# Two attention layers on one core: the last phase in halves of the queries, its first half's closing chain inside it, and row maxima seven slots ahead

## The chip, the cores and the metric

One core of one Trainium2 chip runs the whole program in one launch. The metric is the device time of one execution in microseconds (us). Engines: PE is TensorE (matmul), PEld its weight loads, DVE VectorE, ACT ScalarE, POOL GpSimd, SP the queue that issues the DMAs.

## What is computed

Four sequences (batches) of 512 tokens with 128 channels pass two blocks of attention and feed-forward, everything behind a layer norm and with a residual. Cut to what matters:

```python
x = x + latent_attention(layernorm(x))     # layer 0: 16 heads, causal softmax
x = x + ffn_int4_lora(layernorm(x))        # one 128x128 product and a low-rank one
x = x + circulant_attention(layernorm(x))  # layer 1: 16 heads of 8, softmax without a mask
h = square(relu(layernorm(x) @ W_fc.T))    # 512 features
y = h @ W_proj.T
mem = 0
for _ in range(5):                         # spiking neuron, five steps
    reset = mem > 1
    mem = 0.9 * mem + y - reset
    count += (mem > 1)
x = x + count / 5
```

The softmax subtracts each row's maximum. The result is in float32; scores are products of bf16 parts that together carry float32.

## The kernel before

The attention of one layer for one batch is a *phase*; eight phases run one after the other in the order `PHASES` (line 48): three batches of layer 0, batch 0 of layer 1, the last batch of layer 0, then batches 1 to 3 of layer 1. A phase has 16 *slots*: four groups of four heads, and in each group four blocks of 128 keys. In slot s, PE computes the scores of four heads for that key block against the queries (`score_tile`, "E" fills, keys on the partitions), ACT takes their exponentials into `probs` (`exp_tile`), and one slot later PE multiplies them with v (`times_v`), adding to `heads_bank` over two groups (eight slots). In layer 1 a score tile is one head by 512 queries; in the causal layer the later key blocks have fewer queries, and two heads share a tile (`TILES`).

The row maxima have to be known before the scores: a second set of score matmuls ("M" fills, queries on the partitions, `score_unit`) runs `LEAD` = 6 slots ahead; DVE reduces each unit (`reduce_unit`, L1101). When a group's last unit is done, DVE splits its 4 x 4 maxima into two bf16 parts (`split_max`, L1108 and L1110), PE transposes them (`turn_max`), ACT copies them (`take_max`), and SP writes them by two DMAs into a row of `q_stack` (`load_max_rows`), so that the score matmul itself subtracts the maximum. `MAX_AT` = 2.5 puts this in the middle of the third slot of the group before.

The order on every engine is written out by `order_of(slot)`: fills at even fractions of a slot, the product with v of the slot before at 0.55, every eighth slot `take_heads` (ACT, copy of `heads_bank`) and one slot later `turn_heads` (PE) and `divide_heads` (DVE), and the *side steps*, whose slots are listed by hand in `SIDE_AT`. All engines work through the same list, each strictly in order, with semaphores between them. ACT reads a ring of four PSUM banks, DVE one of three, in the order of use (`ACT_ORDER`, `DVE_ORDER`); PE waits for the use four (three) before.

Side chains: "q" and "m" make the inputs of the two attention layers, "e" is what follows layer 1: heads turned, `out` product, norm, second transposes, four feed-forward chunks (`fc`: PE, then relu and square on ACT), two `drive` products of half the tokens (L840), then on DVE `decay` and `fire` for steps 2 to 5, each with a `spike` on POOL, and `count` (20 matmuls against the identity, L848) with the result on DVE and its store by SP. The chain of batches 0 to 2 runs within a later phase; that of batch 2 lies in the last phase, at slots 114.9 to 127.6 (the last phase is slots 112 to 127). Its drives stand at 121.4 and 121.8, its count at 127.6.

The last batch has no later phase. Its chain is `TAIL`: behind the last slot, in two halves of the tokens (h = 0 and 1), interleaved by hand, with products into an idle bank (`IDLE_PRODUCTS`, L903) between the steps. There the odd chunks' relu and square are on DVE and the even ones' on ACT.

Of the kernel before, what the change touches and what calls it, by code (L numbers as in the profile page):

```python
# [11 lines left out]
P = 128  # L12
# [3 lines left out]
GROUP = 4  # L16
# [34 lines left out]
LEAD = 6  # L51
# [16 lines left out]

def layer_of(slot):
    return PHASES[slot // PHASE_SLOTS][0]  # L70
# [6 lines left out]
def units_of(slot):  # L77
    return UNITS[layer_of(slot)][slot % BLOCKS]


def tiles_of(slot):
    return TILES[layer_of(slot)][slot % BLOCKS]

# [5 lines left out]
ALL_GROUPS = SLOTS // BLOCKS  # L89
# [14 lines left out]
def pairs_of(slot):  # L104
    tiles = [("E", slot, t) for t in range(len(tiles_of(slot)))]
    ahead = slot + LEAD
    units = [("M", ahead, u) for u in range(len(units_of(ahead)))] if ahead < SLOTS else []
    rounds = len(tiles) // 2
    out = []
    for k in range(rounds):  # L110
# [18 lines left out]
TAIL = ([(step, h) for step in ("heads", "turn", "out", "scale", "turn2") for h in range(2)]  # L129
        + [(f"chunk{f}", 0) for f in range(CHUNKS)]  # L130
        + [("chunk0", 1), ("chunk1", 1), ("drive", 0), ("chunk2", 1), ("decay2", 0), ("spike1", 0), ("fire2", 0),
           ("chunk3", 1), ("drive", 1)]
        + [(step, 0) for step in SPIKES[3:-1]] + [(step, 1) for step in SPIKES[:4]] + [("count", 0)]
        + [(step, 1) for step in SPIKES[4:]])

IDLE_PRODUCTS = {("heads", 1): 2, ("turn", 0): 1, ("turn", 1): 1, ("out", 0): 2, ("out", 1): 9, ("turn2", 0): 2, ("turn2", 1): 2}
# [28 lines left out]
for _n in range(BATCHES - 1):  # L165
    _from = PHASE_SLOTS * (PHASES.index((1, _n)) + 1) + (8 if _n == 0 else 0)
    SIDE_AT[("e", _n)] = {_k: _v + _from for _k, _v in E_STEPS.items()}


PV_AT, MAX_AT, HEADS_AT, TAKE_HEADS_AT = 0.55, 2.5, 1.5, 0.5  # L170
# [12 lines left out]

def order_of(slot):

    group, at = divmod(slot, BLOCKS)
# [4 lines left out]
    if group > 0 and group % 2 == 0:  # L191
        if at == int(TAKE_HEADS_AT):
            out.append((TAKE_HEADS_AT % 1, ("take_heads", group // 2 - 1)))
        if at == int(HEADS_AT):
            out.append((HEADS_AT % 1, ("heads", group // 2 - 1)))
    if at == int(MAX_AT) and group + 1 < ALL_GROUPS:
        out.append((MAX_AT % 1, ("max", group + 1)))
# [12 lines left out]
def enter(kind, what):  # L210
# [7 lines left out]
    elif kind == "side":  # L218
        chain, step, n = what
# [15 lines left out]
for _step, _h in TAIL:  # L235
    enter("side", ("t", _step, _h))
# [34 lines left out]
def build_program(nc, x_in, w_dq, w_uq, w_dkv, w_uk, w_uv, w_o, ffn_w, ffn_bias, ffn_a, ffn_b,  # L271
                  wq_c, wq_b, wk_c, wk_b, wv_c, wv_b, wo_c, wo_b, w_fc, w_proj, out):
    with ExitStack() as ctx:
# [109 lines left out]
        hidden_odd_ready, tail_heads, tail_result = sem("hidden_odd_ready"), sem("tail_heads"), sem("tail_result")  # L383
# [1167 lines left out]
```

## Time and profile before

| | us |
|---|---|
| median of 3 runs (466.43 to 467.29) | 467.2 |
| the profiled execution, whole | 470.79 |
| its span | 469.0 |
| granted TensorE clock over the span, of full speed | 0.937 |
| PE busy | 404.6 (86%) |
| DVE busy | 362.3 (77%) |
| ACT busy | 293.0 (62%) |
| POOL busy | 152.4 (33%) |

Where the phases lie in the profile: the first scores start at 40.3 us, the last phase (slots 112 to 127) runs from 388.8 to 442.15, and the closing chain from there to 469.0. A busy PE is not PE at its peak, since the ends of its pipelined matmuls are modelled; a wait for several semaphores is put down to the one that came last. Each engine's idle time counts only where it is on the chain that ends last.

### The profile page before, as it was taken

Reading aid. Unit: us, or ns where it says so; the run is one execution under the profiler, and the core shown is the slowest. Engines: PE = TensorE matmul, PEld = TensorE weight load, DVE = VectorE, ACT = ScalarE, POOL = GpSimd, SP = SyncE. Lnnn points to the kernel's source line nnn. Section 1 sums busy time; section 2 is a strip of 40 time slices with the busy share of each in tenths; the row PEclk is TensorE's granted clock in tenths of the full one; section 3 lists DMA queues with packets and bytes.
Section 4 is the critical chain, followed back from the end, with each engine's and each line's share of the span. In section 5 each row is a group of like instructions: output and inputs, shape, how many; then the busy total and the mean of one; then the engine's idle time right before and its main releaser. Section 6 shows DMA issues by size and latency. Waiting matters only on the chain.

```text
span 469.0 us, 9143 instructions
## 1 busy us (share of the span) xinstructions
PE 404.6 (86%) x3394; PEld 165.1 (35%) x3395; DVE 362.3 (77%) x799; ACT 293.0 (62%) x621; POOL 152.4 (33%) x189
## 2 busy tenths in 40 slices
PE   4758989998988899999888997889999879998993
PEld 2423544554534331234443341222322312223361
DVE  5376896787698989966887669788996798967266
ACT  2413667675856577797565775458779566796630
POOL 7602233323535252013224416422230230205225
PEclk9865999998999899999997998689999999999996
DMA  3664311330141022103110211200311000000000
GB/s 94 104 121 107 88 48 47 93 82 2 24 115 36 3 63 74 36 1 80 36 36 2 51 31 34 58 1 2 80 35 36 1 3 22 2 1 2 22 1 23
DMA packets 25280, 19.91 MB, mean 42 GB/s; under 512 B 4418, under 2 KB 24532, under 8 KB 25236
## 3 DMA queue, kind: packets, MB, share of 16 engines
q1 hardware_dynamic: 24276, 16.97, 15.4%
q0 software_dynamic: 960, 2.36, 1.9%
q8 instruction: 27, 0.44, 0.4%
q14 instruction: 17, 0.14, 0.1%
HBM read 3.59 MB, written 1.05 MB: 10 GB/s over the span
## 4 chain that ended last, share of the span: by engine, by line
PE 50%; DVE 30%; ACT 10%; issue 5%; POOL 4%; DMA 2%; POOLq 0%; SPq 0%; DVEq 0%; ACTq 0%
DVE row_max L1101 19%; PE heads_bank L1007 15%; PE bank_dve L945 9%; ACT probs L1366 6%; PE bank_act L919 5%; PE bank_act L810 3%; PE bank_act L840 2%; PE bank_dve L779 2%; PE bank_act L774 2%; PE bank_dve L960 2%; PE bank_act L832 2%; PE bank_dve L990 2%; PE bank_act L960 1%; PE bank_act L983 1%; DVE membrane L1211 1%
## 5 line engine op out<-in xcount | busy, mean ns | idle before, releaser
L1101 DVE TENSOR_REDUCE row_max<-bank_dve 128x1 f32<-128x512 f32 (+2 forms) x448 | 268.0, 646 | 60.1 <-PE bank_dve L960 29.3
L1366 ACT ACTIVATE probs<-bank_act 128x512 f32<-128x512 f32 (+1 forms) x448 | 224.8, 575 | 91.9 <-PE bank_act L960 45.0
L945 PE MATMUL bank_dve<-k_stack,q_stack 62*128 62x512 bf16 (+3 forms) x512 | 152.2, 361 | 29.5 <-DVE row_max L1101 22.8
L919 PE MATMUL bank_act<-q_stack,k_stack 64*128 64x512 bf16 (+3 forms) x512 | 131.6, 353 | 3.2 <-DMA q_stack<-max_rows 1.3
L1007 PE MATMUL heads_bank<-probs,v_ones 128*18 128x512 f32 (+3 forms) x1024 | 120.7, 542 | 0.5 <-ACT probs L1366 0.2
L945 PEld LDWEIGHTS bank_dve<-k_stack,q_stack 62*128 62x128 bf16 x512 | 39.7, 95 | 168.1 <-DVE row_max L1101 141.3
L960 PE MATMUL bank_dve<-mask_qk,pick 64*128 64x64 bf16 (+1 forms) x384 | 43.4, 207 | 0.0
L919 PEld LDWEIGHTS bank_act<-q_stack,k_stack 64*128 64x128 bf16 x512 | 34.8, 95 | 21.9 <-ACT probs L1366 10.5
L960 PE MATMUL bank_act<-mask_kq,pick 64*128 64x64 bf16 (+1 forms) x384 | 41.5, 204 | 0.0
L960 PEld LDWEIGHTS bank_dve<-mask_qk,pick 64*128 64x128 bf16 x384 | 32.0, 100 | 5.9 <-issue 1.5
L960 PEld LDWEIGHTS bank_act<-mask_kq,pick 64*128 64x128 bf16 x384 | 29.9, 98 | 8.0 <-issue 1.4
L663 POOL TENSOR_TENSOR rest<-full_q,parts_q 128x512 f32<-128x512 f32 x6 | 6.9, 1156 | 70.0 <-ACT full_q L1413 51.6
L1007 PEld LDWEIGHTS heads_bank<-probs,v_ones 128*18 128x18 f32 x1024 | 18.0, 97 | 25.7 <-issue 10.3
L712 POOL TENSOR_SCALAR spikes<-membrane 128x512 bf16<-128x512 f32 x12 | 19.2, 1605 | 10.1 <-DVE membrane L1211 10.0
L1375 ACT COPY max_rows<-bank_act 32x128 bf16<-32x128 bf16 x32 | 8.1, 252 | 21.9 <-PE bank_act L983 21.9
L709 POOL TENSOR_SCALAR spikes<-drive 128x512 bf16<-128x512 f32 x3 | 4.9, 1636 | 51.0 <-ACT drive L1357 51.0
L587 POOL TENSOR_SCALAR var_eps_m<-mean_var_m 128x4 f32<-128x4 f32 x8 | 1.8, 229 | 55.1 <-DVE mean_var_m L1133 55.1
L587 POOL TENSOR_SCALAR var_eps_e<-mean_var_e 128x4 f32<-128x4 f32 x3 | 0.6, 198 | 42.5 <-DVE mean_var_e L1133 42.5
L840 PE MATMUL bank_act<-hidden,proj_t 128*128 128x256 f32 x48 | 11.9, 390 | 2.7 <-ACT hidden L1430 2.7
L832 PE MATMUL bank_act<-normed_t_e,fc_t 128*128 128x512 f32 x24 | 13.5, 645 | 0.0
L990 PE MATMUL bank_dve<-ident,heads_t 128*128 128x128 f32 x60 | 9.8, 286 | 3.0 <-DVE row_max L1101 2.6
L983 PE MATMUL bank_act<-ident_bf,max_parts 128*32 128x128 bf16 x32 | 7.3, 229 | 5.0 <-DVE max_parts L1110 3.5
(230 smaller groups left out, 457.9 us busy)
## 6 DMA issues: line engine op xcount, KB each, us to landing
k_stack<-parts_k SPq DMA_DIRECT2D x36, 128.0 KB, 2.9
q_stack<-parts_q SPq DMA_DIRECT2D x36, 128.0 KB, 2.4
x_normed<-in_L_attn_x_dram SPq DMA_DIRECT2D x4, 256.0 KB, 4.3
x_added<-in_L_attn_x_dram SPq DMA_DIRECT2D x4, 256.0 KB, 3.3
q_stack<-max_rows SPq DMA_DIRECT2D x64, 4.0 KB
k_stack<-minus_ones SPq DMA_DIRECT2D x6, 128.0 KB, 3.4
q_stack<-parts_q SPq DMA_DIRECT2D x12, 64.0 KB, 3.4
k_stack<-parts_k POOLq DMA_DIRECT2D x12, 64.0 KB, 2.9
```

Source lines behind the costliest of these rows:

```text
L712: pool.tensor_scalar(spikes[:, k - 1, :], membranes[k % 2][:], -THRESHOLD, None, ALU.is_lt).then_inc(spike_ready, 1)
L810: pe.matmul(bank[:], w[:], normed_t["q" if l == 0 else "m2"][:], start=True, stop=True).then_inc(act_full, 1)
L832: pe.matmul(bank[:], fc_t[:, f * P:(f + 1) * P], normed_t["e"][:], start=True, stop=True).then_inc(act_full, 1)
L840: last = pe.matmul(bank[:, 0:TOKENS // 2], proj_t[:, f, :], hidden[:, f, cols], start=(f == 0), stop=(f == CHUNKS - 1))
L919: return pe.matmul(bank_of(("E", slot, t))[:, k * width:(k + 1) * width], k_stack[n][lo:lo + ROWS, pair, kb * P:(kb + 1) * P], q_stack[n][ ...
L945: return pe.matmul(bank_of(("M", slot, u))[:, k * width:(k + 1) * width], q_stack[n][lo:lo + MAX_ROW, pair, qb * P:(qb + 1) * P], k_stack[ ...
L960: return pe.matmul(to[:, :, begin:begin + HALF], weights, triangle.rearrange("p (o q) -> p o q", o=1).to_broadcast([HALF, heads_here, HALF ...
L983: pe.transpose(bank[0:32, 0:P // 2].bitcast(BF16), max_parts[group % 2][:].rearrange("p a t c -> p (a t c)"), ident_bf[:]).then_inc(act_fu ...
L990: last = pe.transpose(bank[:, b * P:(b + 1) * P], heads_t[couple % 2][:, b * P:(b + 1) * P], ident[:])
L1007: last = pe.matmul(heads_bank[32 * j:32 * j + V_COLS, first:TOKENS], v_ones[n][:, kb * COUPLES + g2, gp, j, :], probs[slot % P_RING][:, be ...
L1101: dve.tensor_reduce(to, scores, AX_X, ALU.max).then_inc(dve_read, 1)
L1366: act.activation(probs[slot % P_RING][:, begin:begin + len(js) * width], act_bank(use)[:, 0:len(js) * width], ACT.Exp).then_inc(act_read, 1)
```

## The change

- The last phase (`LAST` = slot 112 on) is cut by halves of the queries instead of blocks of keys: eight *rounds* of two slots. Rounds 0 to 3 do the four groups of heads for queries 0 to 255, rounds 4 to 7 for queries 256 to 511. A slot covers two key blocks; a tile is two heads by 256 queries (`BY_HALF`), again 512 columns, four tiles a slot. `times_v` does two sets of four matmuls of 256 columns per slot instead of one set of four of 512. Heads are taken, turned and divided per half, every four slots.
- The maxima follow the rounds: in the last phase a split, a transpose, a copy and two DMAs for every two slots, eight instead of four; a round's maxima are turned 3.8 slots ahead of it.
- `LEAD` 6 becomes 7 for the whole kernel; `MAX_AT` is now counted from the round's last unit: for the earlier phases slot 1.7 of the group before instead of 2.5. The opening ahead of slot 0 has seven slots of maxima.
- The first half's closing chain moves into slots 122.5 to 127.76 (`TAIL_AT`), up to its fourth spike; its last steps and the second half's whole chain form the new end (`END_AT`), where batch 2's count now stands too. With the two drives of batch 2 now at 124.02 and 124.42, its decays follow from 124.78.
- The tail has tiles and semaphores of its own (older tiles that are free by then), so that it can run beside batch 2's chain. Idle products stay for the second half only.

```diff
-LEAD = 6
+LEAD = 7
+LAST = SLOTS - PHASE_SLOTS
+LAST_ROUND = LAST // BLOCKS
+ROUNDS = LAST_ROUND + 2 * GROUPS
+HALF_QUERIES = TOKENS // 2
+def first_slot(r):
+    return r * BLOCKS if r < LAST_ROUND else LAST + 2 * (r - LAST_ROUND)
+def queries_half(r):
+    return (r - LAST_ROUND) // GROUPS if r >= LAST_ROUND else None
...
 def tiles_of(slot):
+    if slot >= LAST:
+        return BY_HALF + BY_HALF
     return TILES[layer_of(slot)][slot % BLOCKS]
+def keys_of(slot, t):
+    return 2 * at_of(slot) + t // 2 if slot >= LAST else slot % BLOCKS
...
-TAIL = ([(step, h) for step in ("heads", "turn", "out", "scale", "turn2") for h in range(2)]
...
+TAIL_AT = {"turn": 122.50, "out": 123.30, "scale": 124.30, "turn2": 124.78, "chunk0": 125.26, "chunk1": 125.40, "chunk2": 125.60, "chunk3": 125.74, "drive": 127.28, "decay2": 127.28, "spike1": 127.28, "fire2": 127.28, "decay3": 127.28, "spike2": 127.28, "fire3": 127.28, "decay4": 127.28, "spike3": 127.28, "fire4": 127.28, "decay5": 127.76, "spike4": 127.76}
+END_AT = {0: {"fire5": 0.27, "spike5": 2.30, "count": 3.05},
+ 1: {"heads": 0.00, "turn": 1.00, "out": 2.00, "scale": 3.00, "turn2": 4.00, "chunk0": 5.00, "chunk1": 5.10, "chunk2": 5.20, "chunk3": 5.30, "drive": 7.00, "decay2": 8.00, "spike1": 8.00, "fire2": 8.10, "decay3": 9.00, "spike2": 9.00, "fire3": 9.10, "decay4": 10.00, "spike3": 10.00, "fire4": 10.10, "decay5": 11.00, "spike4": 11.00, "fire5": 11.10, "spike5": 12.00, "count": 13.00},
+ 2: {"count": 0.73}}
+IDLE_PRODUCTS = {("heads", 1): 2, ("turn", 1): 2, ("out", 1): 9, ("turn2", 1): 2}
...
+SIDE_AT[("e", BATCHES - 2)] = {"turn": 114.99, "out": 115.99, "turn2": 118.29, "fc0": 119.29, "fc1": 119.94, "fc2": 120.44, "fc3": 120.94, "drive0": 124.02, "drive1": 124.42, "decay2": 124.78, "spike1": 125.12, "fire2": 125.12, "decay3": 125.12, "spike2": 125.12, "fire3": 125.12, "decay4": 125.12, "spike3": 125.12, "fire4": 125.12, "decay5": 125.35, "spike4": 125.35, "fire5": 126.13, "spike5": 126.78}
-PV_AT, MAX_AT, HEADS_AT, TAKE_HEADS_AT = 0.55, 2.5, 1.5, 0.5
+PV_AT, MAX_AT, HEADS_AT, TAKE_HEADS_AT = 0.55, 0.7, 1.5, 0.5
...
+    for r in range(1, ROUNDS):
+        position = first_slot(r + 1) - LEAD + MAX_AT + (0.5 if r >= LAST_ROUND else 0)
+        at[int(position)].append((position % 1, r))
...
+                blocks = sorted({keys_of(slot, t) for t in range(len(tiles_of(slot)))})
+                for kb in blocks:
+                    first, _ = queries(slot, kb)
+                    for j in range(GROUP):
+                        t = next(t for t, js in enumerate(tiles_of(slot)) if j in js and keys_of(slot, t) == kb)
+                        begin, width = prob_at(slot, t, j)
+                        last = pe.matmul(heads_bank[32 * j:32 * j + V_COLS, first:first + width],
```

## Rows read from the trace of the kernel before

**Rows 1.** Page, busy time of each engine.

```profile
PE 404.6 (86%) x3394; PEld 165.1 (35%) x3395; DVE 362.3 (77%) x799; ACT 293.0 (62%) x621; POOL 152.4 (33%) x189
```

**Rows 2.** Windows by stage: the last phase, and the tail behind it (busy us, instructions).

```profile
388.80:442.20 53.40, 48.70 (x314) 15.16 (x313) 37.94 (x72) 41.01 (x83) 11.88 (x9) 1.00 0.02 6
442.20:469.00 26.80, 17.23 (x90) 11.25 (x91) 16.13 (x48) 6.06 (x16) 9.41 (x12) 0.85 0.07 20
```

**Rows 3.** Timeline of DVE, last phase and tail (start, busy us, what).

```profile
389.73 4.96 DVE L1101 TENSOR_REDUCE row_max<-bank_dve 128x1 f32<-128x512 f32 x8
396.48 0.17 DVE L1110 TENSOR_TENSOR max_parts<-row_max,max_parts 128x16 bf16<-128x16 f32 x1
...
443.14 0.26 DVE L1235 RECIPROCAL inv_sum<-bank_dve 128x16 f32<-128x16 f32 x1 [1.28 <-PE bank_dve L863]
443.43 0.36 DVE L1242 TENSOR_TENSOR heads<-bank_dve,inv_sum 128x64 f32<-128x64 f32 x2
```

**Rows 4.** Timeline of PE, slots 121 to 124 of the last phase.

```profile
419.02 0.60 PE L919 MATMUL bank_act<-q_stack,k_stack 64*128 64x512 bf16 x2
...
420.99 1.97 PE L840 MATMUL bank_act<-hidden,proj_t 128*128 128x256 f32 x8 [1.15 <-ACT hidden L1430]
...
427.02 0.92 PE L919 MATMUL bank_act<-q_stack,k_stack 64*128 64x512 bf16 x4
...
432.07 0.61 PE L919 MATMUL bank_act<-q_stack,k_stack 64*128 64x512 bf16 x4 [1.02 <-DMA q_stack<-max_rows]
```

**Rows 5.** Timeline of ACT, slots 124 to 127.

```profile
432.49 7.95 ACT L1366 ACTIVATE probs<-bank_act 128x512 f32<-128x512 f32 x16 [0.89 <-PE bank_act L919]
```

**Rows 6.** Timeline of PE, products with v: 256 columns (causal phase), 512 (last phase).

```profile
101.02 0.63 PE L1007 MATMUL heads_bank<-probs,v_ones 128*18 128x256 f32 x8
101.58 0.33 PE L945 MATMUL bank_dve<-k_stack,q_stack 62*128 62x384 bf16 x1
...
436.89 1.05 PE L1007 MATMUL heads_bank<-probs,v_ones 128*18 128x512 f32 x8
437.87 1.04 PE L919 MATMUL bank_act<-q_stack,k_stack 64*128 64x512 bf16 x4
```

**Rows 7.** Chain of waits in order of time, the tail (start, us, what).

```profile
439.90 1.22 PE bank_dve L848 x20
441.12 1.03 PE heads_bank L1007 x8
...
450.15 0.41 PE bank_act L876 x2
...
450.99 0.43 PE bank_act L880 x2
...
453.58 1.74 PE bank_act L888 x8
...
455.34 0.38 ACT drive L1454
...
461.03 0.54 DVE decayed L1275
...
466.25 0.42 DVE result L1293
```

**Rows 8.** Timeline of POOL, spikes of batch 2.

```profile
429.56 6.69 POOL L712 TENSOR_SCALAR spikes<-membrane 128x512 bf16<-128x512 f32 x4
```

**Rows 9.** Timeline of PE, the first scores.

```profile
40.31 0.61 PE L919 MATMUL bank_act<-q_stack,k_stack 64*128 64x512 bf16 x2 [0.79 <-issue]
```

**Rows 10.** Windows of 5 us with the granted clock (behind POOL's column).

```profile
290.00:295.00 5.00, 3.75 (x20) 0.56 (x16) 4.79 (x17) 2.07 (x4) 2.05 (x3) 0.53 0.00 0
295.00:300.00 5.00, 5.00 (x26) 0.88 (x25) 4.06 (x7) 2.32 (x5) 3.55 (x3) 0.50 0.29 77
375.00:380.00 5.00, 3.56 (x20) 0.74 (x20) 5.00 (x9) 3.08 (x6) 2.12 (x2) 1.00 0.00 0
```

More of the change, by code:

```diff
@@ L105, in pairs_of @@
     tiles = [("E", slot, t) for t in range(len(tiles_of(slot)))]
-    ahead = slot + LEAD
-    units = [("M", ahead, u) for u in range(len(units_of(ahead)))] if ahead < SLOTS else []
+    units = units_ahead(slot)
     rounds = len(tiles) // 2
@@ L181, with end_steps, max_steps @@
 SIDE_STEPS = side_steps()
+def end_steps():
+    steps = [(at, ("tail", (step, h))) for h in range(2) for step, at in END_AT[h].items()]
+    steps += [(at, ("side", ("e", step, BATCHES - 2))) for step, at in END_AT[2].items()]
+    return [item for _, item in sorted(steps, key=lambda x: x[0])]
+END = end_steps()
+def max_steps():
+    at = {s: [] for s in range(SLOTS)}
+    for r in range(1, ROUNDS):
+        position = first_slot(r + 1) - LEAD + MAX_AT + (0.5 if r >= LAST_ROUND else 0)
+        at[int(position)].append((position % 1, r))
+    return at
+MAX_STEPS = max_steps()
 def order_of(slot):
-    group, at = divmod(slot, BLOCKS)
+    r, at = round_of(slot), at_of(slot)
     pairs = pairs_of(slot)
@@ L217, in enter @@
         DVE_ORDER.append(("heads", what))
-    elif kind == "side":
-        chain, step, n = what
+    elif kind in ("side", "tail"):
+        chain, step, n = what if kind == "side" else ("t",) + what
         if step in ACT_READS[chain]:
@@ L417, in wait_apart, with queries @@
             eng.sem_inc(waited, 1)
-        def q_blocks(l, kb):
-            first = kb * P if l == 0 else 0
+        def queries(slot, kb):
+            h = queries_half(round_of(slot))
+            if h is not None:
+                return h * HALF_QUERIES, HALF_QUERIES
+            first = kb * P if layer_of(slot) == 0 else 0
             return first, TOKENS - first
@@ L757, in _ @@
                         side(*what)
-            for step, h in TAIL:
-                tail(step, h)
+                    elif kind == "tail":
+                        tail(*what)
+            for kind, what in END:
+                (side if kind == "side" else tail)(*what)
         @block.tensor
@@ L1083, in _ @@
                         side(*what)
+                    elif kind == "tail":
+                        tail(*what)
             times_v(SLOTS - 1)
-            for step, h in TAIL:
-                tail(step, h)
+            for kind, what in END:
+                (side if kind == "side" else tail)(*what)
         @block.vector
@@ L1277, in tail @@
+                    dve.scalar_tensor_tensor(out=decayed_here[:, cols], in0=last[:, cols], scalar=sign * DECAY,
+                                             in1=drive_here[:, cols], op0=ALU.mult, op1=ALU.add).then_inc(tail_decay[h], 1)
                 elif step[:-1] == "fire":
[L1278 to L1281 removed]
@@ L1519, in _ @@
                         side(*what)
-            for step, h in TAIL:
-                tail(step, h)
+                    elif kind == "tail":
+                        tail(*what)
+            for kind, what in END:
+                (side if kind == "side" else tail)(*what)
 _INS = ['L0_attn_x', 'L0_attn_W_dq', 'L0_attn_W_uq', 'L0_attn_W_dkv', 'L0_attn_W_uk', 'L0_attn_W_uv', 'L0_attn_W_o',
```

337 lines of the change are left out of this document (173 added, 164 removed).

## The prediction

> **What bounds the kernel now.** The page's busy table comes first: TensorE (PE) is busy 86% of the span, VectorE (DVE) 77% [rows 1]. Shares mix stages, so the windows come next: in the last phase PE is busy 48.7 of 53.4 us and DVE 37.9; behind it lie 26.8 us of closing chain, PE busy 17.2, DVE 16.1, and nobody full [rows 2]. Two regimes, then. The timeline of DVE shows why the first part of the phase goes at DVE's pace: eight row maxima take 4.96 us, 0.62 each, four per slot, so 2.5 us a slot before anything else DVE does [rows 3]. PE's timeline shows the second part: slot 121 (419.02 to 427.02) takes 8.0 us because both drives of batch 2 sit in it, and slots 122 to 127 run from 427.02 to 442.15, 15.1 us [rows 4, 7]. Where no side work interferes, ScalarE (ACT) sets the pace: 16 exponentials in 7.95 us, 2.0 us a slot [rows 5]. The chain of waits then walks the tail, from the last product with v (end 442.15) to the last result (end 466.67) and its store (469.0): a latency chain over all engines, the two halves interleaved [rows 7].
>
> The profiled execution took 470.8 us (span 469.0); the median of the runs is 467.2. I sum differences against the profile and apply them to the median.
>
> **The change, part by part.**
>
> *The tail becomes one half's chain: gain.* Before, 26.85 us pass from the end of the last product (442.15) to the span's end. After, only the second half is left there. What one half needs alone: the first half's drive was copied by 455.72 [rows 7], 13.6 us after 442.15. In that, PE gave 0.8 us to the other half's second transposes (450.15, with two idle products) and 0.9 us to two of its chunks (0.43 each) before the drive (453.58): 11.8 alone. From the start of a half's decays to its result: 461.03 to 466.67, 5.64, less 0.43 for the other half's result that DVE does inside: 5.2. Store: 466.67 to 469.0, 2.3. Together 19.3. New in the way: the order at the end puts the count of batch 2 (20 matmuls, 1.22 us, which stood ahead of the last product before) and two idle products (0.43, as between 450.56 and 450.99 [rows 7]) between the second half's head transposes and its turn, where DVE's division takes 0.65 (443.14 to 443.79 [rows 3]): with the waits round it +0.9. DVE has the first half's decays ahead of that division, whose fourth firing waits for a GpSimd (POOL) spike; POOL first works off batch 2's five spikes (four in 6.69 us [rows 8]), started by a drive now three slots later. I count the division to be ready 0.8 us late, which the 0.9 covers; each further us would come on top. Tail 20.2: a gain of 6.6 (bounds 5 to 7.5).
>
> *Slots 119 to 127: loss.* Slots 119 and 120 keep their work. Slot 121 loses two drives (1.97 each, one behind a wait of 1.15 [rows 4]), its four maxima and half of its transposes; with four exponentials (2.0) and the rest of the last fc chunk it takes about 3.3: -4.7. Slots 122 to 127 gain work that PE does in order:
> 122: ACT 2.0, the turn's copy 0.38 as the drive's at 455.34 [rows 7], a max copy, an estimate of 0.25 below that: 2.6.
> 123: PE scores 0.6 (432.07 [rows 4]), product with v 1.1, out's four small matmuls, an estimate of 0.5 from the 0.41 of two transposes [rows 7]: 2.2.
> 124: scores 0.6, two drives 3.9, product 1.1, second transposes 0.4: 6.1 (rounded up; ACT starves).
> 125: ACT 2.0, a copy 0.4, relu and square of two chunks, four passes like the drive's copy (1.6): 4.0; PE 0.6 + 4 x 0.43 + 1.1 + transposes 0.3 is less.
> 126: 2.0.
> 127: scores 0.6, the drive 1.74 [rows 7], product 1.1: 3.4.
> The last product: 1.1.
> Sum 21.4 against 15.1: +6.3. Both together +1.6. The wait for the maxima's DMA (1.02 at 432.07 [rows 4]) is already out of the new sum: the maxima of the last round now leave in slot 122 for slot 126. If the 2.2 us of PE waits that the old slots had (1.15 and 1.02) come back in other places, it is +3.8.
>
> *The product with v in two halves.* Eight products of 512 columns step on after 0.98 us (436.89 to 437.87), eight of 256 after 0.56 (101.02 to 101.58) [rows 6]. A slot now does two groups of 256. I take 2 x 0.56 = 1.12, bounds 0.98 and 1.12; in the DVE-bound slots it is hidden, in 122 to 127 it is in the 1.1 above. The scores behave alike: two matmuls of 256 columns for one of 512, the same columns.
> The Trainium skill, page "TensorEngine Tiling (Array Packing)", section Tiling Modes, states: "Changing tiling mode (not just tile) drains the TensorE". By that, two groups in the same mode in a row would pay the fixed part once and take 0.98 us, and the sum would be 0.8 us lower over slots 122 to 127; no row here has two groups of 256 in a row.
>
> *More rounds, under a full DVE: loss.* Each round splits its maxima on DVE: a cast and a difference of 0.17 each, 0.35 [rows 3]. Up to slot 118 there are now seven such splits for the last phase (slots 106, 108 ... 118) instead of three (109, 113, 117): +1.4, of which two lie in the phase before, also full of DVE work. The division of heads that stood in slot 121 is halved and comes in slot 117: +0.65 [rows 3]. Nothing covers them while DVE is the bound. Four more max transposes (0.2) and copies (0.25) lie on PE and ACT, which have that room. Sum +2.05. PE is nearly as full there, so coupling may add up to 1; I take 0.3.
>
> *Maxima seven slots ahead.* The opening computes one more slot of maxima (two units) before the first scores. Today the first scores start at 40.31, 0.8 us after the last opening maxima [rows 9], waiting for the first max rows; two more units, 1.3 us of DVE, fit mostly beside that: +0.5 (bounds 0 and 1.3). In the causal phases the lead changes which scores stand beside which maxima: before, the two slots of four with most of the maxima stood beside the two lighter score slots; now one of them stands beside a heavier. The DVE sum of four slots is the same either way. I take 0; both signs are possible, and I bound it by 3 us each way, less than the clock stretch priced below. In the unmasked phases every slot has the same maxima, so the pairing doesn't change. The stack loads have one slot less before their first maxima; their issue ends some two slots ahead, so I count nothing. The max rows leave about 0.8 slot earlier within a round: waits for them elsewhere are a few tenths.
>
> **Sum.** -6.6 + 1.6 + 2.05 + 0.3 + 0.5 = -2.2. Profile 470.8 to 468.6; median 467.2 to 465.0.
>
> **Rivals.**
> - *The waits come back* (slots 121 to 127). PE goes strictly in order, and out, second transposes, chunks and the drive each stand behind a DVE, POOL or ACT step one slot earlier. If the 2.2 us of old waits return there, 467.2. For it: chunks 1 and 3 queue on DVE behind the whole decay chain of batch 2 (some 6 us after its drive); by my count chunk 3 is ready at about 17.9 us after slot 122's start, and PE wants it at about 19.0. Against: that 1 us of slack, and steps spaced half a slot or more.
> - *The clock falls: slower.* From 290.3 on the granted clock was 0.50 for some 10 us, that is 1.2 GHz (0.53 over 290 to 295, 0.50 over 295 to 300 [rows 10]); it fell while DVE was busy 4.79 of 5 us and PE 3.75. The phase before the last has a like stretch (375 to 380: DVE 5.00, PE 3.56) and kept 1.00 [rows 10]. The change puts two more splits into it and lengthens it. Should PE's share there drop enough for the clock to go to 1.2 GHz for as long as it did at 290, up to half of 10 us is lost: +5, 470. It decides against me from a loss of about 2.2, so 4.5 us of half-clocked full PE suffice. For it: the two stretches look alike and one of them fell. Against: only 0.7 us is added to some 15.
> - *The lead helps.* If the new pairing of the causal phases saves PE some of its waits for DVE's banks, or a half-clock stretch there goes, 3 us more: 462.
> - *The product pays its fixed part once*, as its 512-column form does: 0.8 us less in the slots above, and less coupling with DVE (0.3): 463.9. The rule of the Trainium skill quoted above would have it so.
>
> **Chances.** Forecast 465.0: 0.32. The product's rival 463.9: 0.15. The lead: 0.10. The waits come back, about even: 0.18. Slower, by the clock or a late division or drive: 0.25. A measurement of this kernel tells some 0.2% (0.9 us) from no change. So faster 0.57, same 0.18, slower 0.25. The range takes in the lead's gain with the lower product below (461.0) and the clock's fall above (470.0), the bounds of the lead (3) and of the tail (1.6) with them.
>
> **What would show it.** Right: the last product ends some 4 us later (less the profile's drift) and the tail behind it is 20 us instead of 26.85; slot 124 is the longest of its phase, with both drives back to back and ACT idle some 3.5 us; DVE is still full up to slot 118, with a split every second slot; the product with v steps on after 1.0 to 1.1 us. Wrong: a granted clock of 0.50 inside slots 96 to 127; PE waiting for DVE's chunk 3 before the drive; the second half's division more than 1 us behind its transposes; first scores later than 41.6; causal phases whose length moves by more than 3 us.

## The result and the profile after

The median fell from 467.09 us (20 runs) to 465.16 us (20 runs, 462.79 to 468.14): ratio 0.9956, 95% interval 0.9937 to 0.9975, so 1.9 us faster. The forecast was 465.0 us. The profiled execution took 465.58 us with a span of 463.0, 6.0 us below the span of before. Its mean granted clock of TensorE, as a share of full speed, was 0.950 against 0.937; at the price found further down (2.0 us per 0.01) that is 2.6 of the 4.1 us between 6.0 and 1.9.

Page of the changed kernel, busy time of each engine; it answers to [rows 1]:

```profile
PE 399.8 (86%) x3585; PEld 173.5 (37%) x3587; DVE 360.1 (78%) x810; ACT 295.2 (64%) x626; POOL 152.2 (33%) x189
```

Windows of the changed kernel, cut at the first exponentials of slots 112, 119 and 122 and at the end of the last product with v; they answer to [rows 2] (span, then busy us and instructions of PE, PEld, DVE, ACT, POOL; granted clock, DMA share, GB/s):

```profile
386.54:409.99 23.45, 20.53 (x217) 9.03 (x216) 22.06 (x50) 17.35 (x37) 3.35 (x4) 1.00 0.05 14
409.99:421.43 11.44, 11.08 (x90) 3.60 (x89) 6.63 (x16) 10.85 (x23) 0.00 (x0) 1.00 0.01 1
421.43:442.91 21.48, 20.48 (x198) 10.96 (x198) 12.02 (x27) 15.84 (x36) 11.31 (x9) 1.00 0.01 2
442.92:462.98 20.06, 11.89 (x79) 7.74 (x81) 10.92 (x31) 3.09 (x8) 6.79 (x9) 0.86 0.09 27
```

The tail is 20.06 us. DVE is full up to slot 118 (22.06 of 23.45), from there PE is (11.08 of 11.44, 20.48 of 21.48).

Timeline of PE in the changed kernel: a product with v in the DVE-bound part (two groups of eight), and slots 123 and 124; they answer to [rows 6] and [rows 4]:

```profile
391.36 1.06 PE L1101 MATMUL heads_bank<-probs,v_ones 128*18 128x256 f32 x16
392.35 0.39 PE L1036 MATMUL bank_dve<-k_stack,q_stack 62*128 62x512 bf16 x1
...
426.24 0.39 PE L1010 MATMUL bank_act<-q_stack,k_stack 64*128 64x256 bf16 x4
426.56 3.72 PE L934 MATMUL bank_act<-hidden,proj_t 128*128 128x256 f32 x16
...
430.53 1.06 PE L1101 MATMUL heads_bank<-probs,v_ones 128*18 128x256 f32 x16
431.52 0.44 PE L971 MATMUL bank_act<-ident,normed_m 128*128 128x128 f32 x2
431.89 0.39 PE L1010 MATMUL bank_act<-q_stack,k_stack 64*128 64x256 bf16 x4
```

Two groups of 256 columns step on in 0.99 us (391.36 to 392.35). Slot 124 takes 5.65 us (426.24 to 431.89) with both drives back to back, and is the longest slot behind the DVE-bound part. ACT is idle for 2.4 us of it, where 3.5 were expected.

Timeline of PE in the changed kernel's tail, which answers to [rows 7]:

```profile
443.50 0.41 PE L957 MATMUL bank_dve<-ident,heads_t 128*128 128x128 f32 x2 [0.58 <-ACT heads_t L1532]
443.96 0.38 PE L995 MATMUL heads_bank<-k_stack,ident_bf 128*128 128x512 bf16 x1
444.18 1.28 PE L942 MATMUL bank_dve<-ident_bf,spikes 128*128 128x128 bf16 x20
445.29 0.39 PE L962 MATMUL bank_act<-ident,heads 128*128 128x128 f32 x2
...
450.27 0.41 PE L971 MATMUL bank_act<-ident,normed_m 128*128 128x128 f32 x2 [0.85 <-DVE normed_m L1351]
...
453.90 1.03 PE L980 MATMUL bank_act<-x_biased,proj_t 128*128 128x256 f32 x4
```

And DVE there: the second half's division, its output step, and the last result, which answer to the division in [rows 3] and the result in [rows 7]:

```profile
444.13 0.25 DVE L1218 RECIPROCAL inv_sum<-bank_dve 128x16 f32<-128x16 f32 x1
444.41 0.36 DVE L1226 TENSOR_TENSOR heads<-bank_dve,inv_sum 128x64 f32<-128x64 f32 x2
...
446.95 0.42 DVE L1338 TENSOR_TENSOR x<-bank_dve,x_biased 128x256 f32<-128x256 f32 x1 [0.77 <-PE bank_dve L966]
...
460.18 0.42 DVE L1383 SCALAR_TENSOR_TENSOR x<-bank_dve,x 128x256 f32<-128x256 f32 x1 [0.54 <-PE bank_dve L989]
```

The division is done at 444.77, half a us before the turn starts at 445.29: the turn waits not for it but for batch 2's count (444.18), which stands ahead of it on PE.

### Stretches of slots

For the experiments one more thing is read from each trace: the start of the first exponential of every slot on ACT. A *stretch* is the time between two of them. It repeats to 0.02 us from one execution to the next in nearly every stretch that runs at full clock, so differences of a tenth can be told from single traces. A star marks a stretch with a part at 1.2 GHz (granted clock 0.50); starred ones are compared only with those whose part is as long, and get no sum. "Changed" is the changed kernel, the other names are those of the experiments below. Stretches of four slots, us:

```
slots      before  lead alone  max later  lead six  changed
4-7          8.91        7.83       9.78      9.19     7.83
12-15       11.66       10.68      12.70     11.66    10.68
16-19       10.30        9.69      11.59     10.30     9.69
48-51       12.20       11.67     12.59*     12.20    11.67
60-63       12.12       11.53      11.53     12.12    11.53
92-95       12.68       12.05      12.05     12.67    12.05
104-107     16.39       16.42      16.39     16.38    16.73
120-123     15.99       14.51      16.04     11.51    11.79
```

The last phase and the tail, us (slots 112 to 118, 119 to 121, 122 to the end of the last product, the tail, sum):

```
                 112-118  119-121  122-end   tail    sum
before             21.73    15.98    14.66  26.88  79.25
lead alone         22.18    15.69    13.54  26.87  78.28
lead six           22.81    11.88    21.12  20.07  75.88
changed            23.45    11.44    21.48  20.06  76.43
chain behind       23.45    11.44    16.55  27.11  78.55
changed again     24.78*    11.45    21.49  20.06
drives back       24.78*    15.70    18.51  20.00
more casts        26.02*    11.45    21.49  20.06
drives thin        23.46    11.45    19.07  20.01  73.99
groups apart       23.78    11.98    21.48  20.01  77.25
count later        23.47    11.45    21.48  19.96  76.36
both later         22.51    11.82    21.48  19.71  75.52
both later, six    22.22    12.06    21.12  19.70  75.10
```

The runs that were timed, each group beside the kernel before on one chip, max later against 467.24 on another (median us, ratio to the kernel before with its 95% interval, mean granted clock of the runs):

```
before            467.41                            0.949
lead alone        466.12   0.9951 (0.9921 to 0.9982)  0.947
chain behind      467.84   0.9986 (0.9958 to 1.0013)  0.943
drives back       465.61   0.9955 (0.9930 to 0.9979)  0.948
count later       464.80   0.9940 (0.9912 to 0.9967)  0.945

before            467.27                            0.949
lead six          465.38   0.9951 (0.9922 to 0.9980)  0.948
changed again     465.86   0.9980 (0.9953 to 1.0007)  0.944
more casts        468.50   1.0025 (1.0001 to 1.0049)  0.942
drives thin       462.36   0.9902 (0.9867 to 0.9936)  0.949

before            467.23                            0.952
both later        463.68   0.9918 (0.9886 to 0.9951)  0.950
both later, six   463.48   0.9919 (0.9892 to 0.9946)  0.953

max later         474.42   1.0167 (1.0142 to 1.0193)  0.953
```

The groups apart were executed once (463.72 us), so only their stretches are used.

Within one kernel a run's span follows its mean granted clock: over all these runs, each against the mean of its own kernel, 0.01 of clock goes with 2.0 us (correlation -0.8). "At equal clock" below means a span brought to 0.947 by that slope: the kernel before 466.0, the lead alone 463.6, lead six 463.4, the changed kernel 462.7, each to about 0.3 us.

### The profile page after: what moved, and what is told of

Same layout as the page of the kernel before. It is cut to its first block, busy times and chain, and to the rows that moved or that the text cites. A ratio compares the mean times of both kernels' runs of the same rounds, so it can differ in the third digit from the quotient of the medians.

```text
span 463.0 us, 9559 instructions
## 1 busy us (share of the span) xinstructions
PE 399.8 (86%) x3585; PEld 173.5 (37%) x3587; DVE 360.1 (78%) x810; ACT 295.2 (64%) x626; POOL 152.2 (33%) x189
## 2 busy tenths in 40 slices
DMA packets 25425, 19.96 MB, mean 43 GB/s; under 512 B 4562, under 2 KB 24676, under 8 KB 25380
## 4 chain that ended last, share of the span: by engine, by line
PE 49%; DVE 34%; ACT 8%; POOL 4%; issue 4%; POOLq 0%; DVEq 0%; ACTq 0%
DVE row_max L1199 23%; PE heads_bank L1101 15%; PE bank_dve L1036 8%; PE bank_act L1010 5%; ACT probs L1457 5%; PE bank_act L904 3%; PE bank_act L934 2%; PE bank_dve L1081 2%; PE bank_act L926 2%; PE bank_act L868 2%; PE bank_dve L1051 2%; PE bank_dve L873 2%; DVE stats_m L1231 1%; PE bank_act L1051 1%; DVE membrane L1313 1%
## 5 line engine op out<-in xcount | busy, mean ns | idle before, releaser
L1101 PE MATMUL heads_bank<-probs,v_ones 128*18 128x512 f32 (+3 forms) x1152 | 118.6, 494 | 1.9 <-ACT probs L1457 1.7
L1036 PEld LDWEIGHTS bank_dve<-k_stack,q_stack 62*128 62x128 bf16 x512 | 41.1, 95 | 147.5 <-DVE row_max L1199 122.4
L1010 PEld LDWEIGHTS bank_act<-q_stack,k_stack 64*128 64x128 bf16 x576 | 36.9, 95 | 22.0 <-issue 11.0
L1101 PEld LDWEIGHTS heads_bank<-probs,v_ones 128*18 128x18 f32 x1152 | 21.1, 97 | 35.5 <-ACT probs L1457 14.7
L1081 PE MATMUL bank_dve<-ident,heads_t 128*128 128x128 f32 x62 | 11.4, 307 | 6.8 <-DVE row_max L1199 6.2
L1081 PEld LDWEIGHTS bank_dve<-ident,heads_t 128*128 128x128 f32 x62 | 7.1, 150 | 10.9 <-DVE row_max L1199 8.8
```

Source lines behind the costliest of these rows:

```text
L1010: return pe.matmul(bank_of(("E", slot, t))[:, k * width:(k + 1) * width], k_stack[n][lo:lo + ROWS, pair, kb * P:(kb + 1) * P], q_stack[n][ ...
L1036: return pe.matmul(bank_of(("M", slot, u))[:, k * width:(k + 1) * width], q_stack[n][lo:lo + MAX_ROW, pair, qb * P:(qb + 1) * P], k_stack[ ...
L1081: last = pe.transpose(bank[:, k * P:(k + 1) * P], heads_t[couple % 2][:, b * P:(b + 1) * P], ident[:])
L1101: last = pe.matmul(heads_bank[32 * j:32 * j + V_COLS, first:first + width], v_ones[n][:, kb * COUPLES + g2, gp, j, :], probs[slot % P_RING ...
```

## The experiments

### The lead and the halves, each alone

The lead alone, in the kernel before:

```diff
-LEAD = 6
+LEAD = 7
-PV_AT, MAX_AT, HEADS_AT, TAKE_HEADS_AT = 0.55, 2.5, 1.5, 0.5
+PV_AT, MAX_AT, HEADS_AT, TAKE_HEADS_AT = 0.55, 1.7, 1.5, 0.5
```

> The kernel before with maxima seven slots ahead instead of six, each round's max copy 0.8 slot earlier, nothing else. My sum takes the lead at 0: ratio to the kernel before 0.999 to 1.001, last phase and tail as before (53.4 and 26.8 us), the stretch before slot 112 moving only with the time at half clock. Rival (the lead brings the gain, since the stretch before slot 112 is 3.2 us shorter in the changed kernel's profile): 3 us less there whatever the clock, ratio 0.994.

Measured: ratio 0.9951, at equal clock 2.4 us less. My 0 falls for the lead by itself. Of the 19 stretches between slots 4 and 103 that both run at full clock 12 are shorter, six longer and one the same, 4.6 us less in sum: 2.8 in the causal phases (slots 0 to 47 and 64 to 79) and 1.8 in the unmasked ones. Some of it goes back in the starred ones (slots 40 to 43: 13.10 with a part at 1.2 GHz before, 13.40 at full clock here). The rival's 3 us is not far off, but it comes in many small pieces. The last phase, which I had unchanged, is 0.97 us shorter too.

The halves and the chain alone, in the changed kernel:

```diff
-LEAD = 7
+LEAD = 6
-PV_AT, MAX_AT, HEADS_AT, TAKE_HEADS_AT = 0.55, 0.7, 1.5, 0.5
+PV_AT, MAX_AT, HEADS_AT, TAKE_HEADS_AT = 0.55, 0.5, 1.5, 0.5
```

> The changed kernel with maxima six slots ahead, as before; rounds by halves and the closing chain stay. After the run of the lead alone there are two theories. First: the lead's seventh slot shortens nearly every stretch of four slots that runs at full clock (before against the lead alone: slots 4 to 7 8.91 to 7.83 us, 12 to 15 11.66 to 10.68, 48 to 51 12.20 to 11.67), some 2.5 us in all, and the halves with the chain bring 1.4 on top. Then this kernel has the stretches of before up to slot 104 to 0.1 us, and its ratio to the kernel before is 0.996 to 0.998. Second (my prediction): the lead is worth nothing, ratio 0.994 to 0.996.

Measured: ratio 0.9951, median 1.9 us less. The ratio lies in the range of the second theory and below that of the first, but the early stretches decide: they are those of before, as the first theory said, within 0.1 us in all but slots 4 to 7 (+0.28), 28 to 31 (+0.27) and 44 to 47 (-0.31). The last phase and the tail are 3.37 us shorter than before, so it was the 1.4 us for the halves that the first theory had too small.

So by the ratios each part alone gives what both give together. The changed kernel once more, beside this one:

> The changed kernel once more, beside the others on one chip. Every stretch at full clock repeats to 0.05 us (slots 112 to 115 12.82 us, 116 to 119 15.51, 120 to 123 11.79, tail 20.06); ratio to the kernel before 0.994 to 0.997.

Measured: ratio 0.9980 (0.9953 to 1.0007), above my range. The stretches at full clock repeat; slots 116 to 119, with a part at 1.2 GHz in this trace, took 16.84 us for 15.51. Two things eat the second gain. In the last phase the two parts gain at one place: slot 121 of before had two drives [rows 4] beside the last four maxima of the lead of six. The lead takes the maxima away (slots 120 to 123: 15.99 to 14.51), the halves the drives (11.51); with both it is 11.79. By the sums of the table, lead alone -0.97 and halves alone -3.37, but both -2.82: 1.5 us lost. And the changed kernel's runs had a lower granted clock than those of before beside them (0.944 and 0.949), worth 1.0 us at 2.0 us per 0.01.

### Why the lead helps

Waits of the kernel before around the transposes of the maxima (us in total, times, longest):

```profile
PEld bank_act L983 <- ACT probs L1366: 8.1, 20, 0.9
PE bank_act L983 <- DVE max_parts L1110: 3.5, 7, 0.8
PEld bank_act L919 <- DMA q_stack<-max_rows: 2.5, 3, 1.9
```

In order on PE, the transpose waits for DVE's split or for a bank, and the scores wait for the rows that it sends out. The lines with PEld are waits of the weight loads, part of which pass while PE still works on earlier products; of PE's own idle time in this trace 3.5 us went to the split, 0.6 to a bank and 1.3 to the rows. With the lead alone and in the changed kernel, only this is left of the three, and none of it is PE's own:

```profile
PEld bank_act L983 <- ACT probs L1366: 4.1, 12, 0.7
```

```profile
PEld bank_act L1074 <- ACT probs L1457: 4.0, 12, 0.7
```

With the seventh slot the transposes also stand 0.2 slot later behind their split. To tell the two apart, the kernel before with that alone:

```diff
-PV_AT, MAX_AT, HEADS_AT, TAKE_HEADS_AT = 0.55, 2.5, 1.5, 0.5
+PV_AT, MAX_AT, HEADS_AT, TAKE_HEADS_AT = 0.55, 2.7, 1.5, 0.5
```

> The kernel before with maxima still six slots ahead, and only the transpose and copy of each round's maxima issued 0.2 slot later, at 0.7 of a slot as in the version with seven slots. The trace of before has TensorE waiting ahead of these transposes 3.5 us for VectorE's split (7 times) and 8.7 us for an exponential to free a bank (22 times); with the lead of seven at 0.7 it is 0 and 4.1 us. If the gain of the lead alone is the place of these transposes, this kernel has it too: the waits fall likewise and the ratio to the kernel before is 0.995 to 0.997. If it is the seventh slot, the stretches stay as before (slots 48 to 51 12.20 us, 60 to 63 12.12) and the ratio is 0.999 to 1.001. The max rows then land 0.2 slot later, which may give the scores that wait for them (2.5 us, 3 times, before) up to 1 us more.

Measured: 7.2 us slower than before, ratio 1.0167. Waits of this kernel:

```profile
PEld bank_act L919 <- DMA q_stack<-max_rows: 17.1, 16, 2.0
PE bank_act L919 <- DMA q_stack<-max_rows: 13.3, 14, 1.3
PEld bank_act L983 <- ACT probs L1366: 2.1, 6, 0.5
```

The wait for the split is gone and that for a bank small, as the first theory had it; but the scores now wait for their rows 14 times on PE, 13.3 us (16 times on the weight loads, mostly the same waits), where 1 us more was the allowance. Thirteen of the 14 lie in the causal phases; the other, 1.1 us before slot 124, is that of before [rows 4]. Where PE doesn't wait for rows (slots 60 to 63, 92 to 95, both unmasked) this kernel has the lead's stretches to the hundredth, 11.53 and 12.05; where it does (4 to 19) it is about 1 us above before in each. So in these unmasked stretches it is the later place that brings the gain. With six slots the earlier place meets the split and the later one, in the causal phases, the transfer; the seventh slot makes room for the later place.

In the causal phases, where more than half of the lead's gain lies, this run doesn't show the cause, since the seventh slot also changes which scores stand beside which maxima. The traces point to that: in slots 12 to 19, which the lead alone shortens by 1.59 us, PE of before doesn't wait for a split at all, but for DVE's maxima to free a bank. Before, and with the lead alone:

```profile
PE bank_dve L945 <- DVE row_max L1101: 1.6, 4, 0.4
```

```profile
PE bank_dve L945 <- DVE row_max L1101: 0.6, 2, 0.3
```

In slots 8 to 11, which become 0.50 us longer, the same wait grows from 0.4 to 1.0 us. No run changes this pairing by itself, so it stays argued.

### The terms of the sum

The chain of the first half behind the last slot again, the rest as changed (in the order of before and with its idle products):

```diff
-TAIL_AT = {"turn": 122.50, "out": 123.30, ...
+TAIL_AT = {}
-END_AT = {0: {"fire5": 0.27, "spike5": 2.30, "count": 3.05},
+TAIL_ORDER = ([("heads", 1)] + [(step, h) for step in ("turn", "out", "scale", "turn2") for h in range(2)]
...
+END_AT = {h: {step: float(k) for k, (step, of) in enumerate(TAIL_ORDER) if of == h} for h in range(2)}
...
+                if use[0] == "t":
+                    dve.wait_ge(dve_read, DVE_AT[use])
```

> The changed kernel with its rounds by halves, but the first half's closing chain stands behind the last slot again, interleaved with the second half's in the order of before. My sum: slots 122 to 127 lose the chain's products (turn 0.43, out 0.5, second transposes 0.43, four chunks 1.7, drive 1.9: 5.0 us), so the last product ends some 4.5 us earlier than in the changed kernel (57.35 us after slot 112's start there), at about 53; the tail goes back to 26.85, with batch 2's count in it 27.5. Net 2 to 3 us more than the changed kernel, ratio to the kernel before 1.000 to 1.002. Rival (the chain hides in waits that are there anyway): the last product stays at 57, ratio 1.011. Other rival (the chain is what makes PE wait in slots 122 to 127): the last product ends 7 us earlier, ratio 0.995 as the changed kernel's.

Measured: the last product 4.93 us earlier (16.55 against 21.48), the tail 27.11, together 2.1 us more than the changed kernel, as expected; the ratio, 0.9986 (0.9958 to 1.0013), came out below my range, which its interval overlaps. PE's work adds up in order, and both rivals fall: the chain neither hides in waits nor makes them.

Both drives of batch 2 back in slot 121:

```diff
-"drive0": 124.02, "drive1": 124.42,
+"drive0": 121.40, "drive1": 121.80,
```

> The changed kernel with both drives of batch 2 back in slot 121, its decays and spikes where the change has them. My sum goes by PE's order: work that is moved within slots 121 to 127 costs the same, slot 121 grows from 3.3 to about 6 us, slot 124 falls from 5.65 to about 2.5, and the whole stays within 0.6 us of the changed kernel: ratio to the kernel before 0.994 to 0.997. Rival (ACT starving in slot 124 is paid for later): 1.5 us less, ratio 0.992. Other rival (the drives meet their wait for the last square of batch 2 again, 1.15 us before): ratio 0.998.

Measured: slots 119 to 121 take 4.26 us more, 122 to the end 2.97 less, 1.3 us more in all. My 0.6 was too narrow, and the wait of the second rival is there; its ratio of 0.998 is not, as the runs gave 0.9955 (0.9930 to 0.9979). Timeline of PE in this kernel:

```profile
418.44 1.97 PE L934 MATMUL bank_act<-hidden,proj_t 128*128 128x256 f32 x8 [1.18 <-ACT hidden L1523]
```

It is the 1.15 us of before [rows 4], back at the same place. In the changed kernel the first drive follows the scores of slot 124 at once (426.24, 426.56). The change's place for the drives removes that wait. At equal clock this kernel's span is 463.8 us against 462.7, which agrees with the 1.3.

Three of four products left out in each of these two drives:

```diff
-                    for f in range(CHUNKS):
+                    some = CHUNKS if n < BATCHES - 2 else 1
+                    for f in range(some):
...
```

> The changed kernel with three of the four products left out in each of the two drives of batch 2 (its part of the output is then not the reference's): six products of 256 columns, about 0.47 us each, 2.8 us of TensorE in slot 124. My sum for slots 122 to 127 goes by TensorE's order: slot 124 falls from 5.65 to about 2.9 us, the last product ends 2.4 to 2.9 us earlier and the whole is shorter by as much, ratio to the kernel before 0.988 to 0.991. Rival (something else in these slots, the closing chain's steps on VectorE or ScalarE, ends nearly as late): under 1 us, ratio 0.993 to 0.996.

Measured: 122 to the end 21.48 to 19.07, 2.41 us less, ratio 0.9902. The six products took 2.6 of the drives' time (3.72 to 1.13 busy): over nine tenths of PE's work in these slots is paid for.

Three more casts in every split of the last phase:

```diff
...
+                for k in range(3 if r >= LAST_ROUND else 0):
+                    dve.tensor_copy(spare_parts[k][:, :, 0, :], whole)
                 dve.tensor_copy(high, whole).then_inc(max_high, 1)
```

> The changed kernel with three more casts (0.17 us each) in each split of the maxima of the last phase's eight rounds, written to tiles that nobody reads. By my sum nothing covers work on DVE up to slot 118: seven rounds by 0.51, 3 to 3.6 us more than the changed kernel, of which two rounds lie in slots 104 to 111 (0.5 to 1.0 us) and five in slots 112 to 119 (2 to 2.5 us). Rival: TensorE is the nearer bound there (11.36 of 11.6 us in slots 119 to 121), and the casts cost under 1 us.

Measured: 0.23 and 0.23 us more in slots 104 to 111, 0.27 in 112 to 115, and in 116 to 119 0.97 (17.81 against the 16.84 of the repeated changed kernel, both starred): 1.7 in all, half of what I expected. The medians beside each other differ by 2.6 us, at equal clock by about 2.2. Timeline of DVE in this kernel:

```profile
397.47 0.33 DVE L1208 CAST spare_parts<-row_max 128x16 bf16<-128x16 f32 x3
397.71 0.17 DVE L1209 CAST max_parts<-row_max 128x16 bf16<-128x16 f32 x1
397.91 0.17 DVE L1211 TENSOR_TENSOR max_parts<-row_max,max_parts 128x16 bf16<-128x16 f32 x1
```

Three casts of which none waits for another step on in 0.24 us, not 0.51. Seven rounds by 0.24 are 1.7 us, the sum measured, and more than the rival's "under 1 us". But it is uneven: in the stretches at full clock five rounds, 1.2 us of casts, cost 0.74, and the two rounds of the starred stretch cost 0.97. So most of DVE's work there is paid for; that all of it is rests on the starred stretch. The size of the experiment was off, 0.24 us a round for 0.51.

The two groups of the product with v set apart by the slot's last scores and maxima:

```diff
-        out.append((PV_AT, ("pv", slot - 1)))
+        if LAST < slot < SLOTS - LEAD:
+            out += [(PV_AT, ("pv", (slot - 1, 0))), (0.8, ("pv", (slot - 1, 1)))]
+        else:
+            out.append((PV_AT, ("pv", slot - 1)))
...
```

> The changed kernel with the two groups of the product with v in slots 113 to 120 set apart: the second group of eight products is issued behind the last scores and maxima of the slot. If the fixed part (16 products of 256 columns step on in 0.99 us, eight alone in 0.56) belongs to the change from the scores' tiles to the product's, each group alone takes 0.56 us again, 0.13 us more per slot, and the stretch of slots 112 to 119 grows by 0 to 1.0 us. Rival: the fixed part belongs to the first group alone, which waits for the last exponential; then the second group takes 0.43.

Measured, timeline of PE in this kernel, the two groups of one slot:

```profile
391.95 0.63 PE L1105 MATMUL heads_bank<-probs,v_ones 128*18 128x256 f32 x8
392.51 0.39 PE L1039 MATMUL bank_dve<-k_stack,q_stack 62*128 62x512 bf16 x1
392.51 0.39 PE L1013 MATMUL bank_act<-q_stack,k_stack 64*128 64x256 bf16 x2
392.83 0.63 PE L1105 MATMUL heads_bank<-probs,v_ones 128*18 128x256 f32 x8
393.39 0.33 PE L871 MATMUL bank_act<-ident,heads 128*128 128x128 f32 x1
```

Each group steps on in 0.56 us, the second too (392.83 to 393.39): the 0.13 us that two groups in a row save is the price of coming from the scores to the product, and the rival falls. Slots 112 to 118 take 0.33 us more, 119 to 121 0.54. The rule of the Trainium skill, page "TensorEngine Tiling (Array Packing)", section Tiling Modes, that a change of tiling mode drains TensorE, agrees with this. From scores to product the type changes as well, from bf16 to f32, and no run here separates the two.

### A version below both

Batch 2's count behind the second half's out, with fewer idle products:

```diff
- 2: {"count": 0.73}}
+ 2: {"count": 2.50}}
-IDLE_PRODUCTS = {("heads", 1): 2, ("turn", 1): 2, ("out", 1): 9, ("turn2", 1): 2}
+IDLE_PRODUCTS = {("heads", 1): 2, ("turn", 1): 2, ("out", 1): 4, ("turn2", 1): 2}
```

> The changed kernel with batch 2's count behind the second half's out instead of ahead of its turn, and five of the nine idle products behind out left out, which the count replaces. If the count is what the turn of the second half waits for (division ended 0.5 us before the count did): tail 20.05 to about 19.4, ratio to the kernel before 0.994 to 0.995. If the division or the copies decide, no change (0.9956); if the count now stands in the way of the second transposes, 0.5 us more (0.9967).

Measured: the tail is only 0.10 us shorter, 19.96. Timeline of PE in this kernel, the turn:

```profile
444.17 0.41 PE L962 MATMUL bank_act<-ident,heads 128*128 128x128 f32 x2 [0.57 <-DVE heads L1226]
```

The turn came 0.37 us earlier behind the last product (2.00 against 2.37 us) and now waits for the division; but the result that follows the count on DVE then stood ahead of the scale and took 0.25 of it back. The median, 464.80, is lower by more than the trace explains and is not counted for this move.

So, with the count behind the scale (3.02), the same five idle products fewer, and the first half's first division moved out of slot 117:

```diff
- 2: {"count": 0.73}}
+ 2: {"count": 3.02}}
...
-        if at == int(HEADS_AT):
+        if at == int(HEADS_AT) and r != LAST_ROUND + 2:
             out.append((HEADS_AT % 1, ("heads", r // 2 - 1)))
+    if slot == LAST + 8:
+        out.append((0.6, ("heads", LAST_ROUND // 2)))
```

> The changed kernel with two steps moved: the first half's first division of heads from slot 117, where VectorE is full, to slot 120, where it waits for TensorE; and batch 2's count behind the whole out and scale of the second half, with five idle products fewer, so that its result on VectorE no longer stands ahead of the scale (in the run with the count behind out, the turn came 0.37 us earlier after the last product and the scale lost 0.25 of it). By my sum the division costs its full 0.65 us in slots 116 to 119 (15.51 to about 14.9) and the count 0.37 in the tail (20.06 to 19.7): 1.0 us less than the changed kernel. Rival: TensorE is nearly as full in slots 116 to 119, so the division was covered: 15.4 there, 0.4 us less in all.

Measured: slots 112 to 118 22.51 (-0.94), 119 to 121 11.82 (+0.38), tail 19.71 (-0.35): 0.9 us less than the changed kernel; median 463.68, ratio to the kernel before 0.9918 (0.9886 to 0.9951). Under a full DVE the move gave more than the division's 0.65; the rest I put down to its transposes on PE, which wasn't tried. 0.38 comes back at the new place, so the division's move is worth 0.56 net.

The same on lead six:

> The same two steps moved in the kernel with halves and chain and maxima six slots ahead. That kernel's median was within the scatter of the changed kernel's, since the seventh slot's 1 to 2 us at equal clock went with a granted clock lower by 0.004. If that holds, this one is as fast as the version with seven slots, 0.7 to 1.0 us below the changed kernel, ratio to the kernel before 0.993 to 0.995; the division gains less here (0.3), since slots 120 and 121 still have maxima.

Measured: 463.48 us, ratio 0.9919, 75.10 us behind slot 112, 0.78 less than lead six. By the medians the two leads are level here too, again with the higher granted clock at six slots (0.953 and 0.950).

## Why the prediction was right, and where not

*Tail, -6.6: measured -6.8.* One half's chain alone, 20.06 us against the 20.2 worked out. Of the 0.9 for what stands in the way, the late division was too large: it ended 1.86 us after the last product (444.77, 442.91) and before 1.64 [rows 3], 0.2 us later and not 0.8. What the turn waits for is the count of batch 2; without it in front the turn comes 0.37 us earlier, and then it is the division that holds it.

*Slots 119 to 121, -4.7: measured -4.5. Slots 122 to the last product, +6.3: measured +6.8.* Together +2.3 for +1.6. Going by PE's order holds: with the chain out again the end moves by 4.93 us, with six products out by 2.41. Slot 124 took 5.65 us for 6.1; slots 122, 123 and 125 made up for that. The rival of the returning waits didn't come; put back at the old place, the drives meet their 1.18 us at once.

*Splits and division under a full DVE, +2.05, and coupling +0.3: measured 2.25 in the changed kernel, 1.5 without the lead.* The changed kernel against before: 0.53 us in slots 104 to 111 and 1.72 in 112 to 118. By lead six against before it is 0.42 and 1.08; the lead alone adds 0.45 in 112 to 118. So the sum came out near 2.35, but about a third of it is not the splits and the division, and why these cost less than counted is open.

*Product with v, 1.12: missed, the rival's 0.98 was right.* Two groups in a row take 0.99. The 0.8 us that the rival gave for slots 122 to 127 don't show there: their sum grew by more than forecast, not less.

*Together the halves.* By the terms -6.6 + 1.6 + 2.05 + 0.3 = -2.65; by the stretches of lead six -2.95 (-3.37 behind slot 112, +0.42 ahead of it); its median -1.9 against the kernel before. In the changed kernel the same four terms come to -6.8 + 2.3 + 2.25 = -2.3.

*Opening +0.5: not there.* The first scores of the changed kernel, beside those of [rows 9]:

```profile
40.06 0.60 PE L1010 MATMUL bank_act<-q_stack,k_stack 64*128 64x512 bf16 x1
```

Over all traces the first scores start at 39.2 to 40.4 us with seven slots and at 39.5 to 40.3 with six.

*The lead, 0: missed as a statement on the lead, about right in the sum.* One step that failed is "the max rows leave about 0.8 slot earlier within a round: waits for them elsewhere are a few tenths". Around the transposes of the maxima lay over 5 us of PE's own waits (3.5, 0.6 and 1.3) and 10.6 of its weight loads (8.1 + 2.5); the lead alone leaves none of the first and 4.1 of the second. It gains 2.4 us at equal clock. In the unmasked phases, where my pairing gives nothing, slots 48 to 51, 60 to 63 and 92 to 95 are 0.53, 0.59 and 0.63 us shorter; PE waited 0.6, 0.4 and 0.4 us ahead of the transposes there, and for the last two stretches the run with the later place has the same gain. The other step is "I take 0" for the pairing in the causal phases: their stretches at full clock moved by -1.09 to +0.50 us and are 2.8 us shorter in sum, inside its bound of 3. PE's waits for DVE's banks move with them, as the prediction's rival had it; that they are the cause isn't shown.

In the changed kernel 1.5 us of the lead's gain fell together with the halves' gain in slots 120 to 123, and the lower clock took about as much as was left. That the forecast came out within 0.2 us is in this part a cancellation, and so luck.

*The clock's rival.* No long stretch at 1.2 GHz took the place that it feared; the trace of the repeated kernel has parts of slots 108 to 111 and 116 to 119 at 1.2 GHz (16.84 us against 15.51 in the latter). So the prediction's sign of being wrong, a granted clock of 0.50 inside slots 96 to 127, is not in the first trace but in this one; it cost nothing in 108 to 111 (15.63 us in both) and 1.3 us in 116 to 119. Parts at 1.2 GHz lie in those slots in five of the ten traces with seven slots (lead alone, changed again, drives back, more casts, both later) and in none of the four with six. The mean granted clock was lower with seven slots in all three pairs that were timed together (0.947 to 0.949, 0.944 to 0.948, 0.950 to 0.953), but the kernel with drives left out, with the same lead, stood at the level of before, 0.949. This points to the lead and doesn't show it.

## What to carry to other kernels

Before costing a change of distance or lead, list the waits of the small steps that hand a value from one engine to the next (here a transpose, a copy and a transfer): they may be placed too early for their input or too late for their reader, and a change of lead moves both. Two parts of a change that relieve the same slot don't add up (1.5 us were lost here): price each alone and then at the place that both touch. In a stretch that one engine fills, count its work at close to one for one (here 2.41 of 2.6 us on PE, 0.74 of 1.2 on DVE at full clock), and move what is not due out of it.

## What was not expected of the hardware

Stretches at full clock repeat to about 0.02 us, on the chips of all these comparisons, while whole runs scatter by some 0.5% either way; most of that goes with the granted clock. One issue moved by 0.2 slot, some 0.5 us, cost 7.2 us: 14 times the transfer of max rows then ended behind the scores that read it, nearly always in the causal phases, and PE waited 13.3 us for it. Small casts on DVE that don't wait for one another step on in 0.08 us each, half of the 0.17 that each takes by itself.
